# Four-layer attention and expert kernel on one core: a bias moved to GpSimd, two attention loops written in another order, rows numbered by tile, and offsets read without checks

## Chip, cores and metric

The kernel runs on one core of one Trainium2 chip. The metric is the device time of one execution in microseconds (us), shown as the median of several executions. TensorE multiplies matrices (PE in the profile, with PEld for its weight loads), VectorE (DVE), ScalarE (ACT) and GpSimd (POOL) work element by element, and SyncE (SP) issues most of the transfers. Each engine runs its own list of instructions in order and waits on semaphores for the others.

## What is computed

The input `x` has 4 batches of 256 tokens of 128 numbers (1024 tokens, 8 tiles of 128). Four layers follow each other, and each adds two branches to `x`: an attention to a context of 64 rows for each batch, then a network of experts. Each branch begins with a layer norm.

```python
def _L1_xattn_ref(values, keys, query, fm_w, fm_b, fc_w, fc_b):     # second attention
    v, k, q = (feature_map(x, fm_w, fm_b) for x in (v, k, q))       # [exp(z), exp(-z)] of each head
    scores = einsum('nqhd,nkhd->nhqk', q, k) / sqrt(EMBED)
    attn = softmax(scores, -1)
    ...
    return out @ fc_w.T + fc_b
def masked_softmax(scores, mask):                                   # third attention
    exp_scores = exp(clip(scores, -50.0, 50.0))
    ...
    return exp_scores / sum(exp_scores)
```

The experts differ by layer: in the first and second, each expert takes the tokens with its largest gates up to a capacity (320 and 128); in the third, every token is run through all 16 experts with two gates; in the fourth, each token goes to one of 8 experts.

## The kernel before, in words

Everything is one program of hand-written lists, one for each engine; no planner sets the order. The stages run one after the other: first attention (to 68 us of the profiled span), first experts (to 170), second attention (to 244), second experts (to 372), third attention (to 424), third experts, fourth attention (to 550), fourth experts (to the end).

**Second attention** (`attention1` of each engine) works batch by batch, two tiles of 128 tokens each. For one batch b PE turns the normalised tokens (`query`), makes the features (`features`), scores them row by row for the maxima (`row_scores`, L785; DVE's `maxima`, L1885, reads them out of banks 4 and 5), turns the maxima (`turn_max`), scores again with the keys on the partitions (`scores`), and after ACT's exponentials (L1476) makes the denominators (`sums`, L820, bank 7) and the weighted values (`values`, bank 6). DVE's `norm_out` (L1895) takes the reciprocal of bank 7 and multiplies bank 6 by it. PE's `project` (L840) multiplies by the output weights into bank 7 and adds the bias `fc_b` with a matrix product of one row, `ones_row` by `fcb_row` (L846). DVE's `residual` (L1904) adds bank 7 to `x`, and `batch_stats` (L1910) computes the statistics of the next layer norm. Bank 7 is thus used by `sums`, then by `project`, so `sums(b)` waits until `residual(b-1)` has read it (L822). PE's loop (L859) and DVE's loop (L1919) fix the order by hand.

**Third attention** (`attention2`) has the same shape with smaller pieces, and a `clip` on DVE (L1944) between the exponentials and `sums`. Ahead of it PE and ACT prepare the keys of the fourth attention (`keys3`). PE then waits for all of these (L936 to L938), runs 8 filler products (`keep_busy`, L1004) and begins with `turn(0)`; ACT loads the table of its exponential at L1514, behind `keys3`. `keep_busy` and `keep_half` are products of zeros into a bank that nobody reads.

**Rows.** Tokens go to experts through HBM: SP writes rows of `xn` (`rowd0`, `rowd`, `rowd3`), GpSimd gathers rows by index and scatters results by index (into `yd` in the first experts, added into `xd` and `xd_odd` in the second). Token 128 t + p (tile t, partition p) has row 8 p + t in these arrays, so the 8 tiles of a partition lie next to each other. `index_lists` (L2048) and `places` (L2097) work the row numbers out. Between the layers SP loads `yd` (L343) and `xd`, `xd_odd` (L366, L367) back, and DVE adds them (`add_choices`, `add_outputs1`).

**Second experts.** The capacity search (`search`, 10 rounds) runs on DVE and PE; beside its rounds PE and DVE compute a shared expert (`shared1_beside`). Its result is added to `x` after the search, in `add_shared1` (L2154), and only then SP stores `x` (L353) and loads the weights of expert 3 (L354).

**Fourth experts.** Each of 15 blocks of rows belongs to one expert; PE reads the offset of that expert's weights from the tile `eoff` into registers (L1157), checks each of the 15 values against its bounds, waits for weights and row numbers, runs 8 fillers (L1161) and then turns the first gathered block (L1168).

Of the kernel before, what the change touches and what calls it, by code (L numbers as in the profile page):

```python
# [43 lines left out]
def build(nc, x_in, ctxT, fside, qmask, aw0, aw1, fmT, fmb, fcb, aw2, aw3,  # L44
          wr0, wr1, wr2, wr3, fw0, fw1, fw2, fw3, sh1, sh2, out):
    with ExitStack() as ctx:
# [35 lines left out]
        ones_row = sb("ones_row", [1, P])  # L82
# [17 lines left out]
        fcb_row = sb("fcb_row", [1, D])  # L100
# [80 lines left out]
        tok8 = sb("tok8", [P, 1])  # L181
        tok16 = sb("tok16", [P, 1])
        tile_no = sb("tile_no", [P, T])
        tile_p1 = sb("tile_p1", [P, T])
# [22 lines left out]
        row_lo = sb("row_lo", [P, 20], I32)  # L207
# [87 lines left out]
        def _(sp):  # L295
# [11 lines left out]
            sp.dma_start(fcb_row[:, :], fcb.rearrange("(a e) -> a e", a=1)).then_inc(S("aw1_in"), 16)  # L307
# [21 lines left out]
            rowd0_t = rowd0.rearrange("(p t) c -> p t c", t=T)  # L329
# [16 lines left out]
            rowd_t = rowd.rearrange("(p t) c -> p t c", p=P)  # L346
            xd_t = xd.rearrange("(p t) d -> p t d", p=P)
# [15 lines left out]
            xd_odd_t = xd_odd.rearrange("(p t) d -> p t d", p=P)  # L363
# [14 lines left out]
            rowd3_t = rowd3.rearrange("(p t) c -> p t c", p=P)  # L378
# [8 lines left out]
        def _(pool):  # L387
# [19 lines left out]
            def later_constants():  # L407
# [5 lines left out]
                chain(pool.iota(tok8[:, :], pattern=[[1, 1]], base=0, channel_multiplier=T, allow_small_or_imprecise_dtypes=True))  # L413
                chain(pool.iota(tok16[:, :], pattern=[[1, 1]], base=0, channel_multiplier=2 * T, allow_small_or_imprecise_dtypes=True))
                chain(pool.iota(tile_no[:, :], pattern=[[1, T]], base=0, channel_multiplier=0, allow_small_or_imprecise_dtypes=True))
                chain(pool.iota(tile_p1[:, :], pattern=[[1, T]], base=1, channel_multiplier=0, allow_small_or_imprecise_dtypes=True))
# [4 lines left out]
                chain(pool.memset(ones_row[:, :], 1.0))  # L421
# [100 lines left out]
            for layer in range(4):  # L522
# [51 lines left out]
        def _(pe):  # L574
# [188 lines left out]
            def attention1():  # L763
                pe.wait_ge(S("y_in0"), 16)
# [54 lines left out]

                def sums(b):  # L820
                    if b >= 1:
                        pe.wait_ge(S("res2"), 2 * b)  # L822
# [36 lines left out]
                for b in range(-1, B):  # L859
# [6 lines left out]
                    if b >= 0:  # L866
                        project(b)
# [1547 lines left out]
```

## Time and profile before

| What | Value |
|---|---|
| median of 3 executions | 621.38 us (619.04 to 622.2) |
| profiled execution, its own time | 627.9 us |
| its span, first to last instruction | 626.2 us |
| granted clock of TensorE, mean | 0.898 |
| busy: PE, DVE, ACT, POOL | 489.6, 306.3, 182.4, 151.2 us |
| chain that ended last, by engine | PE 45%, DVE 25%, issue 14%, DMA 5%, ACT 5%, POOL 4% |

A row of the timeline gives the start of a group of instructions, its time, the engine, the line of the program, the operation with the tile written and the tile read, and in brackets how long the engine had been idle and what ended that. `x8` counts instructions; a 32-bit matrix product counts more than once. A granted clock of 1.00 is 2.4 GHz and 0.50 is 1.2 GHz.

### The profile page before, as it was taken

The page shows a single profiled execution, that of the slowest core. Times are in us where ns is not written, and L with a number is a line of the kernel's source. Part 1 is how long each engine was busy: PE and PEld are TensorE (multiplying, and loading weights), DVE is VectorE, ACT ScalarE, POOL GpSimd, SP SyncE. Part 2 cuts the span into 40 slices and gives each one's busy share as a digit, 9 for nine tenths or more (in the row PEclk, how much of TensorE's full clock was granted, in tenths as well). Part 3 has the DMA queues.
Part 4 walks back from the last instruction along what each step waited for, and adds up shares of the span by engine and source line. Part 5 has one row for each costly group of instructions (what it writes and reads, how often), then busy time and mean ns, then how long its engine had stood idle before and what let it go on. Part 6 is the DMA issues. An engine that isn't in the chain of part 4 may idle for free.

```text
span 626.2 us, 7686 instructions
## 1 busy us (share of the span) xinstructions
PE 489.6 (78%) x2724; PEld 300.1 (48%) x2724; DVE 306.3 (49%) x782; ACT 182.4 (29%) x375; POOL 151.2 (24%) x173
## 2 busy tenths in 40 slices
PE   5898875599588868675886979869999778765884
PEld 2577553377335535252444654534333346642662
DVE  3887666122354663775122224665444589651221
ACT  2544163144204210200233336412111234311331
POOL 5100100576510001001165551000000133205642
PEclk9988798699989986878699899977999999966998
DMA  7700200144310001001377642002001400022210
GB/s 226 255 1 1 68 4 1 35 125 163 130 58 2 1 0 35 5 1 43 111 206 217 191 89 70 1 1 108 13 26 39 167 11 2 1 67 75 56 30 1
DMA packets 26103, 41.22 MB, mean 66 GB/s; under 512 B 7188, under 2 KB 18845, under 8 KB 25938
## 3 DMA queue, kind: packets, MB, share of 16 engines
q1 hardware_dynamic: 20482, 33.17, 15.8%
q0 software_dynamic: 5296, 7.17, 5.6%
q8 instruction: 22, 0.36, 0.2%
q10 hardware_dynamic: 288, 0.39, 0.2%
q14 instruction: 15, 0.12, 0.1%
HBM read 33.80 MB, written 7.63 MB: 66 GB/s over the span
## 4 chain that ended last, share of the span: by engine, by line
PE 45%; DVE 25%; issue 14%; DMA 5%; ACT 5%; POOL 4%; POOLq 0%; SPq 0%; DVEq 0%; ACTq 0%
PE bank L1099 3%; PE bank L1053 3%; DMA xgr<-rows,idx 3%; PE bank L1061 3%; PE bank L1095 3%; PE bank L1103 3%; PE bank L1007 3%; DVE ind L2170 2%; DVE PT L1897 2%; PE bank L989 2%; PE bank L792 2%; PE bank L1271 2%; DVE mx L1807 2%; DVE rden L1821 2%; DVE lg L1810 2%
## 5 line engine op out<-in xcount | busy, mean ns | idle before, releaser
L459 POOL TENSOR_TENSOR rstd<-ve,neghalf 128x4 f32<-128x4 f32 (+1 forms) x11 | 15.0, 1368 | 245.4 <-DVE ve L1696 152.2
L1007 PE MATMUL bank<-zero_bf 128*128 128x512 bf16 x139 | 44.0, 472 | 15.9 <-issue 8.0
L2260 DVE SCALAR_TENSOR_TENSOR PT<-bank,xgr,sg 128x512 f32<-128x512 f32 x16 | 12.0, 751 | 54.6 <-ACT sg L1591 54.6
L1334 ACT ACTIVATE PT<-bank 128x512 f32<-128x512 f32 (+1 forms) x52 | 28.7, 579 | 32.8 <-PE bank L1282 21.9
L698 PE MATMUL bank<-A,xaT 128*128 128x512 f32 x64 | 32.4, 631 | 2.7 <-ACT xaT L1334 2.7
L1007 PEld LDWEIGHTS bank<-zero_bf 128*128 128x128 bf16 x139 | 15.5, 118 | 37.6 <-issue 22.1
L504 POOL DMA_INDIRECT xgr<-rows,idx x16 | 15.8, 985 | 54.8 <-DVE idx L2095 50.2
L2290 DVE TENSOR_TENSOR PT<-bank,sg 128x352 f32<-128x352 f32 x15 | 7.9, 525 | 41.3 <-ACT sg L1626 41.3
L482 POOL DMA_INDIRECT A<-rows,from_row x15 | 14.5, 964 | 48.8 <-DVE from_row L2081 44.6
L2213 DVE TENSOR_TENSOR PT<-bank,sg 128x512 f32<-128x512 f32 x16 | 11.1, 692 | 29.0 <-ACT sg L1540 29.0
L1432 ACT ACTIVATE pr<-lg 128x1024 f32<-128x1024 f32 x16 | 16.9, 1057 | 27.8 <-DVE lg L1810 27.8
L1053 PE MATMUL bank<-pr,wbig 128*128 128x320 f32 x64 | 24.3, 467 | 0.7 <-ACT pr L1334 0.7
L1540 ACT ACTIVATE sg<-bank 128x512 f32<-128x512 f32 x18 | 10.7, 597 | 44.7 <-PE bank L1099 44.6
L1061 PE MATMUL bank<-PT,wbig 128*128 128x320 f32 x64 | 22.7, 442 | 0.0
L538 POOL TENSOR_TENSOR pr<-pr,rden 128x1024 f32<-128x1024 f32 x8 | 15.2, 1902 | 28.7 <-DVE rden L1823 28.7
L488 POOL DMA_INDIRECT choices<-eo,to_row x20 | 19.7, 987 | 9.7 <-DVE eo L2221 5.2
L712 PE MATMUL bank<-ident,pr 128*128 128x128 f32 x128 | 18.5, 291 | 4.4 <-ACT pr L1432 2.7
L989 PE MATMUL bank<-ind,ones_bf 128*128 128x56 bf16 (+1 forms) x160 | 10.8, 216 | 12.9 <-DVE ind L2170 12.8
L1565 ACT ACTIVATE PT<-bank 128x320 f32<-128x320 f32 x32 | 14.0, 438 | 22.1 <-PE bank L1053 22.1
L567 POOL DMA_INDIRECT result<-lg,to_row x15 | 15.0, 1001 | 22.2 <-DVE lg L2295 16.2
L1334 ACT ACTIVATE pr<-bank 128x384 f32<-128x384 f32 (+1 forms) x23 | 10.5, 472 | 31.8 <-PE bank L1041 16.2
L989 PEld LDWEIGHTS bank<-ind,ones_bf 128*128 128x128 bf16 x160 | 7.9, 105 | 24.3 <-DVE ind L2170 24.2
(409 smaller groups left out, 1134.5 us busy)
## 6 DMA issues: line engine op xcount, KB each, us to landing
wbig<-in_fw SPq DMA_DIRECT2D x16, 768.0 KB, 4.5
wbig<-in_fw SPq DMA_DIRECT2D x8, 544.0 KB, 5.2
wbig<-in_fw SPq DMA_DIRECT2D x8, 512.0 KB, 3.4
wbig<-in_aw SPq DMA_DIRECT2D x1, 2048.0 KB, 11.0
rows<-xn SPq DMA_DIRECT2D x3, 512.0 KB, 3.5
wbig<-in_fw SPq DMA_DIRECT2D x8, 192.0 KB, 2.4
choices<-rowpad SPq DMA_DIRECT2D x1, 1024.0 KB, 15.8
lg<-choices SPq DMA_DIRECT2D x2, 512.0 KB, 4.6
```

The costliest lines, as they stand in the source:

```text
L488: pool.indirect_dma_start(yd, bass.IndirectOffsetOnAxis(to_row[:, 5 * p + k:5 * p + k + 1], 0), eo0[:, 5 * (p % 2) + k, :], None, bounds_c ...
L698: mm = pe.matmul(bank[2 * j + c][:, :], xaT[:, j, :], A[:, b, 8 * c:8 * c + 8, :].rearrange("p h k -> p (h k)"), start=True, stop=True)
L712: mm = pe.transpose(bank[4 + half][:, q * P:(q + 1) * P], pr[:, j, 2 * c:2 * c + 2, :].rearrange("p h k -> p (h k)"), ident[:, :])
L989: mm = pe.matmul(bank[4][:, 0:7 * e], ones_bf[:, :], ind[:, t, 0:7 * e], start=(t == 0), stop=(t == T - 1))
L1007: pe.matmul(bank[free][:, :], zero_bf[:, 0:P], zero_bf[:, :], start=True, stop=True)
L1053: pe.matmul(bank[s % 2][:, 0:CAP[0]], wring[:, e % 4, m * P:(m + 1) * P], xgT0[:, (e // 2) % 2, cols], start=True, stop=True).then_inc(S(" ...
L1061: pe.matmul(bank[6 + e % 2][:, 0:CAP[0]], wring[:, e % 4, 512 + m * P:512 + (m + 1) * P], hh[:, s % 4, 0:CAP[0]], start=(m == 0), stop=(m ...
L1095: pe.matmul(bank[2 * r][:, :], wg, xnT[:, cols], start=True, stop=True)
L1099: pe.matmul(bank[2 * r + 1][:, :], wu, xnT[:, cols], start=True, stop=True).then_inc(S("gu2"), 1)
L1103: pe.matmul(bank[6 + q % 2][:, :], wd, hh[:, q % 2, :], start=False, stop=False, skip_group_check=True).then_inc(S("down2"), 1)
L1334: return act.activation(dst, src, ACT.Copy)
L1432: act.activation(pr[:, j], lg[:, j], ACT.Exp, scale=(1.0 if layer == 0 else SCALE[layer])).then_inc(S("at_p"), 1)
```

## The change

1. The bias of the second attention is loaded to all 128 partitions (`fcb_all`), and GpSimd adds it to `x`, tile by tile, once DVE has read the tile for the layer norm; the product with one row and `ones_row` go. `residual` also waits for these additions (semaphore `biased`).
2. In the second attention the last batch has banks of its own: `sums(3)` writes bank 4 and `project(3)` bank 5, so `sums(3)` no longer waits for `residual(2)`, and it stands ahead of `project(2)`, with 2 fillers between. DVE's loop is written in another order (below).
3. In the third attention ACT's table load moves ahead of the preparation, PE waits for less ahead of `turn(0)` and runs 6 fillers instead of 8, the last two batches get 4 fillers ahead of `project`, and DVE's loop is written in another order (below).
4. Rows are numbered by tile: token 128 t + p has row 128 t + p. All loads and stores of these rows then move single rows of 512 bytes, where some moved runs of 4 or 8 rows; the load of `yd` becomes 4 transfers in place of 2. Some index arithmetic falls away: two operations on `from_row` in the first experts, one product in the second.
5. The shared expert's result is added to `x` in the last two rounds of the search, so that the store of `x` and the load of expert 3's weights come before the gathers; its products stand a round or two earlier.
6. The 15 offsets of the fourth experts are read into registers without the check of bounds.

DVE in the second attention, from the maxima of batch 2 to the reciprocal of batch 2 (`mx` are maxima, `st` and `mv` statistics, `PT` holds the normalised tokens, reciprocals and results). Before:

```order
L1891 TENSOR_REDUCE mx<-bank 128x2x4 x4
L1682 BN_STATS st<-x 128x6
L1683 BN_AGGR mv<-st 128x2
L1682 BN_STATS st<-x 128x6
L1683 BN_AGGR mv<-st 128x2
L1882 TENSOR_SCALAR PT<-x,mv,rstd 128x128 x2
L1897 RECIPROCAL PT<-bank 128x512
L1902 TENSOR_TENSOR PT<-bank,PT 128x512
L1908 TENSOR_TENSOR x<-bank,x 128x128 x2
```

and of the change:

```order
L1899 TENSOR_REDUCE mx<-bank 128x2x4 x4
L1905 RECIPROCAL PT<-bank 128x512
L1910 TENSOR_TENSOR PT<-bank,PT 128x512
L1690 BN_STATS st<-x 128x6
L1691 BN_AGGR mv<-st 128x2
L1690 BN_STATS st<-x 128x6
L1691 BN_AGGR mv<-st 128x2
L1917 TENSOR_TENSOR x<-bank,x 128x128 x2
```

The statistics and the layer norm (`TENSOR_SCALAR`) stood between the maxima and the reciprocal; now the reciprocal follows the maxima at once, the statistics stand behind the multiplication, and the layer norm of a later batch is done earlier.

PE at the end of the second attention, from the last denominators on (`ones1` makes denominators, `aw1_sb` are the output weights, `zero_bf` the fillers). Before:

```order
L845 MATMUL bank7<-aw1_sb,PT 128x128 x2
L846 MATMUL bank7<-fcb_row,ones_row 128x128
L845 MATMUL bank7<-aw1_sb,PT 128x128 x2
L846 MATMUL bank7<-fcb_row,ones_row 128x128
L827 MATMUL bank7<-pr,ones1 32x256 x8
```

and of the change:

```order
L831 MATMUL bank4<-pr,ones1 32x256 x8
L1014 MATMUL bank5<-zero_bf 128x512 x2
L849 MATMUL bank7<-aw1_sb,PT 128x128 x4
...
L849 MATMUL bank5<-aw1_sb,PT 128x128 x4
```

The last denominators stood behind the projection of batch 2 and in its bank; they now stand ahead of it in bank 4.

DVE in the third attention, one batch between two reciprocals (`lg` and `pr` hold the exponentials that are clipped, `qm` is the query mask). Before:

```order
L1951 RECIPROCAL PT<-bank 128x256
L1956 TENSOR_TENSOR PT<-bank,PT 128x256
L1682 BN_STATS st<-x 128x6
L1683 BN_AGGR mv<-st 128x2
L1682 BN_STATS st<-x 128x6
L1683 BN_AGGR mv<-st 128x2
L1946 TENSOR_SCALAR lg<-lg 128x1024 x2
L1962 SCALAR_TENSOR_TENSOR x<-bank,qm,x 128x128 x2
L1951 RECIPROCAL PT<-bank 128x256
```

and of the change:

```order
L1965 RECIPROCAL PT<-bank 128x256
L1970 TENSOR_TENSOR PT<-bank,PT 128x256
L1960 TENSOR_SCALAR lg<-lg 128x1024 x2
L1976 SCALAR_TENSOR_TENSOR x<-bank,qm,x 128x128 x2
L1690 BN_STATS st<-x 128x6
L1691 BN_AGGR mv<-st 128x2
L1690 BN_STATS st<-x 128x6
L1691 BN_AGGR mv<-st 128x2
L1965 RECIPROCAL PT<-bank 128x256
```

The statistics stood ahead of the clip; they now stand behind the residual, while PE makes the next denominators.

```diff
+        fcb_all = sb("fcb_all", [P, D])
-            rowd0_t = rowd0.rearrange("(p t) c -> p t c", t=T)
+            rowd0_t = rowd0.rearrange("(t p) c -> p t c", p=P)
...
-                sp.dma_start(ysum[:, :, 4 * h:4 * h + 4, :], yd.rearrange("(p c t) d -> p c t d", c=2, t=T)[:, :, 4 * h:4 * h + 4, :]
-                             ).then_inc(S(f"y_in{h}"), 16)
+                for c in range(2):
+                    sp.dma_start(ysum[:, c, 4 * h:4 * h + 4, :],
+                                 yd[c * TOK + h * HALF:c * TOK + (h + 1) * HALF, :].rearrange("(t p) d -> p t d", p=P)
+                                 ).then_inc(S(f"y_in{h}"), 16)
...
                     rsqrt(2 * layer)
+                    if layer == 1:
+                        pool.wait_ge(S("aw1_in"), 64)
+                        for t in range(T):
+                            pool.wait_ge(S("xb2"), t + 1)
+                            pool.tensor_tensor(out=x[:, t, :], in0=x[:, t, :], in1=fcb_all[:, :], op=ALU.add).then_inc(S("biased"), 1)
...
                 def sums(b):
-                    if b >= 1:
+                    if 1 <= b < B - 1:
                         pe.wait_ge(S("res2"), 2 * b)
...
+                    if b == B - 2:
+                        sums(b + 1)
+                        keep_busy(2, 5)
                     if b >= 0:
                         project(b)
...
-                pe.wait_ge(S("projT"), 16 + 4)
+                pe.wait_ge(S("projT"), 20 + 8)
+                keep_busy(6, 3)
+                turn(0)
                 pe.wait_ge(S("a_sb"), 22 + 8)
-                pe.wait_ge(S("x_in"), 48)
-                keep_busy(8, 6)
-                turn(0)
...
                     if b + 2 < B:
                         queries(b + 2)
+                    else:
+                        keep_busy(4, 4)
                     project(b)
...
                 _, base = nc.values_load_multi_w_load_instructions(eoff[0:1, 0:BLOCKS], engines=(mybir.EngineType.PE,),
-                                                                   min_val=0, max_val=7 * F3_UNIT)
+                                                                   min_val=0, max_val=7 * F3_UNIT,
+                                                                   skip_runtime_bounds_check_because=
+                                                                   "eoff is min(count, 7) * F3_UNIT with a count of at least 0")
...
-                if i < 6:
-                    up(1 + i // 2, i % 2)
-                else:
-                    down(2 * i - 12)
-                    down(2 * i - 11)
+                for s, which in (((1, 0),), ((1, 1),), ((2, 0),), ((2, 1),), ((3, 0),), ((3, 1),), (), (), (), ())[i]:
+                    up(s, which)
+                for t in ((), (), (), (), (0,), (1,), (2, 3), (4, 5), (6, 7), ())[i]:
+                    down(t)
...
                 if layer == 2:
+                    act.activation(table_try[:, :], neghalf[:, 0:1], ACT.Exp)
                     act.wait_ge(S("attn_done"), 2)
...
                 def residual(b):
                     dve.wait_ge(S("y2_mm"), b + 1)
+                    dve.wait_ge(S("biased"), 2 * b + 2)
...
-                for b in range(B):
-                    if b + 1 < B:
-                        maxima(b + 1)
+                norm_x(2)
+                for b in range(B - 1):
+                    maxima(b + 1)
+                    norm_out(b)
+                    if b + 3 < B:
+                        norm_x(b + 3)
                     if b >= 1:
                         batch_stats(b - 1)
-                    if b + 2 < B:
-                        norm_x(b + 2)
-                    norm_out(b)
-                    residual(b)
+                    if b + 1 < B - 1:
+                        residual(b)
+                norm_out(B - 1)
+                residual(B - 2)
+                batch_stats(B - 2)
+                residual(B - 1)
                 batch_stats(B - 1)
...
-                    dve.tensor_scalar(from_row[:, :], to_row[:, :], 2 * T * (P - 1), 1, ALU.bitwise_and, ALU.logical_shift_right)
-                    chain(dve.tensor_scalar(row_lo[:, :], to_row[:, :], T - 1, None, ALU.bitwise_and))
-                    dve.tensor_tensor(from_row[:, :], from_row[:, :], row_lo[:, :], ALU.bitwise_or).then_inc(S("idx"), 1)
+                    dve.tensor_scalar(from_row[:, :], to_row[:, :], TOK - 1, None, ALU.bitwise_and).then_inc(S("idx"), 1)
```

## Rows read from the trace of the kernel before

**Rows 1.** Timeline of DVE and PE in the second attention, batch 1 of 4.
```profile
207.91 1.29 DVE L1891 TENSOR_REDUCE mx<-bank 128x8 f32<-128x512 f32 x2 [1.22 <-PE bank L792]
209.12 0.28 DVE L1682 BATCH_NORM_STATS2 st<-x 128x6 f32<-128x128 f32 x1
...
210.20 0.60 DVE L1882 TENSOR_SCALAR PT<-x,mv,rstd 128x128 f32<-128x128 f32 x2
...
210.72 3.35 DVE L1897 RECIPROCAL PT<-bank 128x512 f32<-128x512 f32 x1
...
213.05 1.13 PE L781 MATMUL bank<-kblk,fm 128*128 128x256 f32 x4
...
214.10 0.69 DVE L1902 TENSOR_TENSOR PT<-bank,PT 128x512 f32<-128x512 f32 x1
...
215.49 0.48 PE L846 MATMUL bank<-fcb_row,ones_row 1*128 1x128 f32 x2
...
216.96 1.13 PE L792 MATMUL bank<-A,kblk 64*128 64x256 f32 x8
```
**Rows 2.** Timeline of the end of the second attention, batch 3.
```profile
224.95 2.06 ACT L1480 ACTIVATE pr<-bank 128x512 f32<-128x512 f32 x4 [2.08 <-PE bank L815]
...
229.86 1.94 PE L827 MATMUL bank<-pr,ones 128*32 128x256 f32 x16 [0.58 <-DVE x L1908]
...
231.93 3.36 DVE L1897 RECIPROCAL PT<-bank 128x512 f32<-128x512 f32 x1 [1.04 <-PE bank L827]
...
236.07 1.22 PE L845 MATMUL bank<-aw_sb,PT 128*128 128x128 f32 x4 [2.96 <-DVE PT L1902]
...
239.92 0.49 DVE L1908 TENSOR_TENSOR x<-bank,x 128x128 f32<-128x128 f32 x2 [3.91 <-PE bank L846]
...
242.06 1.64 POOL L459 TENSOR_TENSOR rstd<-ve,neghalf 128x8 f32<-128x8 f32 x1 [59.56 <-DVE ve L1696]
```
**Rows 3.** Windows there: busy time and instructions of five engines, clock, DMA share, GB/s.
```profile
230.00:232.00 2.00, 2.00 (x21) 0.85 (x22) 0.86 (x5) 0.00 (x0) 0.00 (x0) 0.50 0.00 0
```
**Rows 4.** GpSimd's products in the fourth attention, a group of the page.
```profile
L538 POOL TENSOR_TENSOR pr<-pr,rden 128x1024 f32<-128x1024 f32 x8 | 15.2, 1902 | 28.7 <-DVE rden L1823 28.7
```
**Rows 5.** Timeline of the third attention.
```profile
386.45 1.28 ACT L1514 ACT_TABLE_LOAD   x1
...
386.53 1.89 PE L1007 MATMUL bank<-zero_bf 128*128 128x512 bf16 x8 [1.30 <-issue]
...
397.19 1.76 DVE L1951 RECIPROCAL PT<-bank 128x256 f32<-128x256 f32 x1 [2.33 <-PE bank L916]
...
412.60 1.30 DVE L1946 TENSOR_SCALAR pr<-pr 128x1024 f32<-128x1024 f32 x2
...
416.56 1.76 DVE L1951 RECIPROCAL PT<-bank 128x256 f32<-128x256 f32 x1 [2.14 <-PE bank L916]
```
**Rows 6.** Line 1157 on PE's queue: duration ns min/median/max, first and last start.
```profile
L1157 PEldq FUSED_REGOPS  x15: 146/146/165, 564.9 to 568.9; - x15
...
L1157 PEldq TENSOR_LOAD <-eoff x1: 1766/1766/1766, 563.1 to 563.1; - x1
```
**Rows 7.** Timeline behind it, and the first gather.
```profile
564.35 1.07 POOL L556 DMA_INDIRECT Vb<-rows,from_row  x1 [15.03 <-DVE from_row L2133]
...
569.27 3.57 PE L1007 MATMUL bank<-zero_bf 128*128 128x512 bf16 x8 [6.65 <-issue]
```
**Rows 8.** DMA issues of the page: count, KB each, median us to landing.
```profile
lg<-choices SPq DMA_DIRECT2D x2, 512.0 KB, 4.6
x<-in_x_in SPq DMA_DIRECT2D x2, 256.0 KB, 3.9
...
xgr<-rows,idx POOLq DMA_INDIRECT x16, 3.7
...
Vb<-rows,from_row POOLq DMA_INDIRECT x15, 3.0
```
**Rows 9.** Chain of waits in order of time, second experts, the first gather.
```profile
293.92 4.11 DMA xgr<-rows,idx
```

More of the change, by code:

```diff
@@ L818, in scores, with sum_bank, out_bank @@
                                 mm.then_inc(S("s2_mm"), 1)
+                def sum_bank(b):
+                    return 4 if b == B - 1 else 7
+                def out_bank(b):
+                    return 5 if b == B - 1 else 7
                 def sums(b):
-                    if b >= 1:
+                    if 1 <= b < B - 1:
                         pe.wait_ge(S("res2"), 2 * b)
@@ L1252, in experts1 @@
                 pe.wait_ge(S("num_t"), 2)
-                for t in range(T):
+                for t in range(1, T):
                     mm = pe.matmul(out, ab(a_num[1], t), ab(large[1], t), start=False, stop=(t == T - 1))
@@ L1544, in experts0 @@
                 for g in range(2):
-                    ins = act.activation(b_num[:, :, g, 0], small[0][:, :, 4 * g:4 * g + 4, :], ACT.Copy, scale=tok16[:, 0:1])
+                    ins = act.activation(b_num[:, :, g, 0], small[0][:, :, 4 * g:4 * g + 4, :], ACT.Copy, scale=tok_p1[:, 0:1])
                 ins.then_inc(S("b_p"), 1)
@@ L1578, in experts1 @@
                 act.wait_ge(S("small"), 2)
-                act.activation(a_num[0], small[1], ACT.Copy, scale=tok8[:, 0:1]).then_inc(S("a_p"), 1)
+                act.activation(a_num[0], small[1], ACT.Copy, scale=tok_p1[:, 0:1]).then_inc(S("a_p"), 1)
                 def turned_in(e):
@@ L1896, in norm_out @@
                     dve.wait_ge(S("o2_mm"), 2 * b + 1)
-                    dve.reciprocal(rd1, bank[7][:, :].rearrange("p (c q) -> p c q", c=2)).then_inc(S("rd2"), 1)
+                    dve.reciprocal(rd1, bank[4 if b == B - 1 else 7][:, :].rearrange("p (c q) -> p c q", c=2)).then_inc(S("rd2"), 1)
                     dve.wait_ge(S("rd2"), b + 1)
@@ L1973, in attention2 @@
                 half_variances(1)
+                clip(0)
+                norm_x(2)
+                norm_x(3)
                 for b in range(B):
-                    clip(b)
-                    if b >= 1:
-                        residual(b - 1)
-                    if b + 2 < B:
-                        norm_x(b + 2)
                     norm_out(b)
-                    if b >= 1:
-                        batch_stats(b - 1)
-                residual(B - 1)
-                batch_stats(B - 1)
+                    if b + 1 < B:
+                        clip(b + 1)
+                    residual(b)
+                    batch_stats(b)
             def ev(t, layer):
@@ L2061, in index_lists @@
                     one_hots(large[0], hi, 24).then_inc(S("large"), 1)
[L2062 to L2063 removed]
+                    chain(dve.scalar_tensor_tensor(out=ev(tile_of, 0), in0=ev(second, 0), scalar=float(TOK),
+                                                   in1=tile128[:, :].unsqueeze(2).broadcast_to([P, T, 8]), op0=ALU.mult, op1=ALU.add))
                     dve.wait_ge(S("small"), 1)
@@ L2146, in shared1_beside @@
             def shared1_beside(i):
-                if i % 2:
-                    s = i // 2
-                    if s == 4:
-                        return
-                    dve.wait_ge(S("sg1"), s + 1)
-                    dve.tensor_tensor(hh[:, s, :], bank[2 * (s % 2) + 1][:, :], sg[:, s % 2, :], ALU.mult).then_inc(S("h1"), 1)
-            def add_shared1():
-                for c in range(2):
+                if i >= 8:
+                    c = i - 8
                     dve.wait_ge(S("down1"), c + 1)
```

61 lines of the change are left out of this document (25 added, 36 removed).

## Prediction, made before the changed kernel was run

> **What bounds the kernel now.** I read the chain of waits first: PE and DVE share it in turns, so an engine's total says little and each stage is read by the wait that ends last in it. Four stages are touched by more than a relabelling, and I read their timelines.
>
> In the second attention, batch 1 [rows 1], DVE is the slow link: when its maxima are done (the last two start at 207.91, done by 209.1) it first takes statistics of an older batch (209.12 to 210.20) and a layer norm (0.60), and only at 210.72 begins the reciprocal of 3.35 and the product of 0.69. PE's projection waits for these and ends at 216.96, where the scores for the next maxima start. At the end [rows 2] PE's last denominators (229.86) wait 0.58 for DVE's residual, though the exponentials they need were done at 224.95 + 2.06 = 227.0; the last reciprocal follows at 231.93 and the projection at 236.07. From 230 to 232 the granted clock is 0.50, the 1.2 GHz level [rows 3], after PE had waited for DVE; the projection's first pair of products (1.22) runs at the same level.
>
> In the third attention [rows 5] PE idles 1.30 before its 8 fillers, and ACT's table load begins at 386.45. From the first reciprocal, 397.19, to the fourth, 416.56, three batches take 19.4, or 6.5 each, of which a reciprocal is 1.76 and a clip 1.30. In the fourth experts [rows 6, 7] PE reads the offsets (1.77 from 563.1) and then checks 15 of them from 564.9 to about 569.1, while the first gather, issued at 564.35, is already on its way; the fillers of 3.57 start only at 569.27.
>
> **Second attention: -9.0 us.** Bias products go: two of some 0.4 in each batch [rows 1] (line 846, one at 215.49, its like ahead of it), 0.85 a batch, all on the path. Batch 0 gains this and 0.1, as no statistics stood there: -1.0. In batch 1 the reciprocal starts at 209.1 in place of 210.72, and the product ends 1.6 earlier. But something else is late next: PE's features of the following batch (213.05 + 1.13 = 214.2 [rows 1]) stand ahead of the projection; they had lost some 0.6 to the same layer norm, so they end near 213.6, and the projection starts there and not at 214.85. That is -1.2, with the bias -2.05, together -3.0 when the last maxima are done. In the last batch the denominators wait for the exponentials alone: 227.0 - 3.0 = 224.0, and 0.7 to 1.2 for the products that stand behind the last of them, so the last reciprocal starts near 224.9 where it was 231.93 [rows 2]: -7.0. DVE is free then: its third reciprocal, product and statistics end at about 224.1. Behind it come 3.36 + 0.69, to 229.0. Residual and statistics of batch 2 (1.6) now stand there on DVE, beside the last projection, which takes 1.3 at 2.4 GHz or 2.3 at 1.2 GHz (before, with the bias: from 236.07 to the residual at 239.92). The last residual and statistics (1.9 with the variance) follow, and `rstd` starts at 232.7 to 233.4 in place of 242.06 [rows 2]. Between -8.7 and -9.4; I take -9.0. The worse bound: the last values product now stands behind `project(2)`; with all of these at 1.2 GHz it ends near 230.3 and the gain is -6.5.
>
> GpSimd's 8 additions are costed at nothing. The trace has none of that shape: 1902 ns for 1024 columns [rows 4] make 0.24 for 128; from above, its slowest small operation takes 1.64 [rows 2]. A batch's two tiles are free for them when its layer norm is done, a reciprocal and a projection (3.35 + 0.69 + 1.3) or more ahead of its residual; two at 1.64 would still fit. The cover is the reciprocals; without it the cost would be two additions a batch, 0.5 to 3.3. Behind them on POOL stands only the next `rstd`.
>
> **Third attention: -5.2 us.** The table load moves to where ACT waits for the second experts' last product. PE idles 1.30 to 386.53 and then runs 8 fillers of 0.24 [rows 5]; 6 fillers from 385.23 end near 386.5, so `turn(0)` starts 1.7 earlier. In the loop the statistics leave the path: a batch is then reciprocal 1.76, product 0.4, and clip to next reciprocal, 416.56 - 412.60 = 3.96 in the last batch at 1.2 GHz [rows 5], some 3.1 where the denominators run at 2.4 GHz (they lose 0.9 by the clock, half of the 1.94 in rows 2). So 5.2 to 5.3; the first batch keeps 0.3 for a turn on PE. Three make 15.9 in place of 19.4: -3.5. Bounds: -4.3 if the last denominators stay at 1.2 GHz, -5.8 if the last projection too runs at 2.4 GHz, for which the new fillers are there.
>
> **Offsets: -4.2 us.** The read of 1.77 stays; the 15 checks (564.9 to 569.1 [rows 6]) go. The fillers then run from about 564.95 to 568.5 at the speed of rows 7, and the first gather is there before, at 564.35 + 3.0 = 567.4 [rows 7, 8]. Bounds: -4.0, and -5.2 where the fillers run at 2.4 GHz and the gather ends the wait.
>
> **Experts' row numbers and shared result: -0.9 us together.** Two index operations in the first experts and one product in the second go, each on the path: -0.4 (0 to -0.6). The first gather of the second experts takes 4.11 [rows 9] beside the store of `x` and a load of 768 KB; with these some 15 us earlier, I take the 3.0 of rows 8: -1.1, from 0 to -1.5. The two additions of the shared result take no time where they go: DVE waits there for PE's counts for about as long as one takes. The shared expert's products come a round earlier, in rounds where PE is at 1.2 GHz: +0.3 (0 to +0.6). `yd` is loaded by four transfers of 256 KB in single rows. Two such transfers (`x<-in_x_in`, 3.9, the second issued 0.5 later) against 512 KB in longer runs (4.6 in the median of both) [rows 8]: +0.3, from -0.7 (both as fast as the quicker one) to +0.9. The store of `x` and the layer-3 loads have slack.
>
> The Trainium skill, "DMA: Bandwidth & Descriptors", section "Anatomy of one DMA — SWDGE (gpsimd) path", gives each transfer a fixed cost of about 2.0 us besides its bytes; were the two halves served one after the other, 5.2 would stand against 3.2 for one, by that estimate +2.0 in place of +0.3 and a sum of -17.6. The trace speaks against it: two such transfers overlap, at 3.9 in the median [rows 8].
>
> **Sum.** -9.0 - 5.2 - 4.2 - 0.4 - 1.1 + 0.3 + 0.3 = **-19.3 us**. The profiled execution took 627.9 (span 626.2 and 1.7 around it), so 608.6 in its terms. It is 6.5 above the median of the runs, 621.38; with the same difference taken off, the forecast is **602.1 us**.
>
> **Rivals.**
> 1. *Half clock at both ends.* PE still waits for DVE in the last batches, and rows 3 show 1.2 GHz behind such a wait; fillers speak against. Then -6.5 and -4.3, the sum -15.9: 605.5 us. Chance 0.2.
> 2. *More comes along.* The first products of the stages behind the two attentions run at 2.4 GHz, or the 12 later gathers of the second experts meet fewer loads: 3 to 5 more, 598 us. For it: the fillers; against: such stages begin behind the same wait for DVE as before. Chance 0.15.
> 3. *Slower: gathers of the second experts.* Rows by tile change the addresses of every gather and every added row. There a gather stands on POOL behind the scatter of an earlier expert, and PE waits for gathers already; median landing is 3.7 [rows 8]. Each us more on the 12 gathers that stand so costs 12. From 1.9 us more each, 22.8, the gains are gone and the kernel ends above: 624.9 us. Nothing in the trace prefers one order of rows (the addresses of one gather lie closer together now), so chance 0.03. A milder form, 1 us each, ends at 614: 0.05.
> 4. *No change.* The three large terms fall on separate stages; none can hide the other, and losing one still leaves over 10. For no change all would have to fail: 0.03.
>
> **Numbers.** The forecast itself (598 to 606) gets 0.54. From the bounds the sum lies between -23.2 and -13.3, 598.2 to 608.1; with rival 2 below and part of the milder form of 3 above, the range is 596 to 610. A measurement here can tell 0.5%, 3.1 us, from no change: faster 0.94, within 0.5% 0.03, slower 0.03.
>
> **What would show it.** In the changed profile: no statistics between maxima and reciprocal in the second attention, reciprocals 10.7 apart at first, the last right behind the exponentials, and `rstd` 9 earlier against the stage's start; a third attention shorter by 5, with `turn(0)` 1.7 earlier; no checks behind the read of offsets and fillers at once; the first gather of the second experts near 3.0. Wrong would be: GpSimd's additions named as what the residual waits for, the `yd` load above 5, longer waits of PE for gathers in the second experts, or the last projections at 1.2 GHz.

## The result, and the profile of the changed kernel

The changed kernel takes 595.13 us in the median of 10 executions, the kernel before 622.26 in the median of 10 on the same chip; the ratio is 0.9574, 95% interval 0.955 to 0.9599. It is faster by 4.3%, some 26.5 us. Forecast were 19.3 us less, 602.1, with a range from 596.0: right in sign and in most of its steps, but too small. Ratios leave out executions that ran in a slow state (here one of the ten, 1115.78; in the second experiment the profiled one, 607.89), medians do not. The profiled execution of the changed kernel took 596.11 (span 594.3), that of before 627.9 (span 626.2), so the two profiles differ by 31.9, some 5 more than the times do.

Where the 31.9 lie, between events that both profiles have. The forecast of a stage stands beside it.

| From | To | before | after | difference | forecast |
|---|---|---|---|---|---|
| start | fillers of the second attention | 174.31 | 173.06 | -1.25 | 0 |
| these fillers | `rstd` behind it | 67.75 | 57.95 | -9.8 | -9.0 |
| `rstd` | first gather, second experts | 51.86 | 50.06 | -1.8 | +0.2 |
| this gather | first added rows | 16.77 | 11.63 | -5.1 | -1.1 |
| first added rows | last added rows | 62.44 | 57.12 | -5.3 | 0 |
| last added rows | `rstd` behind the third attention | 49.29 | 43.68 | -5.6 | -5.2 |
| this `rstd` | first gather, fourth experts | 141.93 | 142.83 | +0.9 | 0 |
| this gather | end of the span | 61.85 | 57.97 | -3.9 | -4.2 |

Three of the four large stages come out near the forecast. The second experts give 12.2 in three pieces where some 1 was forecast. The first and the seventh row say little: in the experiments whose code there is that of the changed kernel, these two stretches take 169.9 to 175.0 and 140.7 to 143.1.

**Second attention.** The chain of waits of the changed kernel at its end (start, us, what):

```profile
215.74 1.04 PE bank L840 x16
...
220.08 0.59 ACT pr L1489
220.71 2.53 PE bank L831 x16
223.34 3.37 DVE PT L1905
226.76 0.57 issue
227.34 0.49 DVE x L1917 x2
...
228.94 0.50 DVE x L1917 x2
...
231.01 1.66 POOL rstd L452
```

The denominators (L831) now follow ACT's exponentials, and the reciprocal follows them; DVE's residual of batch 2 is no longer ahead of them, as it was in [rows 2]. The last reciprocal starts at 223.34 (forecast 224.9), `rstd` at 231.01 (forecast 232.7 to 233.4), against 231.93 and 242.06 in [rows 2]. DVE's timeline has the reciprocals at 196.52, 206.75 and 216.98, 10.2 apart where 10.7 was forecast. The projection runs at 2.4 GHz. GpSimd's additions, in its timeline:

```profile
181.34 1.69 POOL L532 TENSOR_TENSOR x<-x,fcb_all 128x128 f32<-128x128 f32 x4
186.75 0.90 POOL L532 TENSOR_TENSOR x<-x,fcb_all 128x128 f32<-128x128 f32 x2 [3.71 <-DVE PT L1890]
200.93 0.90 POOL L532 TENSOR_TENSOR x<-x,fcb_all 128x128 f32<-128x128 f32 x2 [13.28 <-DVE PT L1890]
```

Two take 0.90, between the bounds of 0.24 and 1.64 for one. The last are done at 201.83, and the residual that needs them stands at 228.94: no one waits for them.

**Third attention.** DVE's timeline, the four reciprocals [rows 5]:

```profile
372.08 1.76 DVE L1965 RECIPROCAL PT<-bank 128x256 f32<-128x256 f32 x1 [1.81 <-PE bank L922]
...
377.65 1.76 DVE L1965 RECIPROCAL PT<-bank 128x256 f32<-128x256 f32 x1 [0.53 <-PE bank L922]
...
388.21 1.76 DVE L1965 RECIPROCAL PT<-bank 128x256 f32<-128x256 f32 x1 [0.25 <-PE bank L922]
```

From the first to the fourth 16.1, forecast 15.9. The idle time ahead of the last is 0.25, where it was 2.14 [rows 5]. The first `turn` starts 13.3 after the last added rows, where it was 15.1: 1.8 earlier, forecast 1.7.

**Offsets.** The first gather of the fourth experts in GpSimd's timeline, and the fillers in PE's [rows 7]:

```profile
536.33 1.07 POOL L554 DMA_INDIRECT Vb<-rows,from_row  x1 [15.03 <-DVE from_row L2143]
```
```profile
536.97 3.57 PE L1014 MATMUL bank<-zero_bf 128*128 128x512 bf16 x8 [2.37 <-DVE to_row L2146]
```

The fillers start 0.64 after the gather's issue, in place of 4.92.

**Second experts.** PE's timeline of the kernel before, from the index products to the first expert, and then of the changed kernel:

```profile
287.72 1.89 PE L1251 MATMUL bank<-kblk 128*128 128x256 bf16 x8 [2.60 <-DVE kblk L2056]
...
292.73 1.89 PE L1007 MATMUL bank<-zero_bf 128*128 128x512 bf16 x8
298.08 0.48 PE L1264 MATMUL bank<-ident,xgr 128*128 128x128 f32 x1 [3.46 <-DMA xgr<-rows,idx]
299.01 2.04 PE L1271 MATMUL bank<-wbig,xgT 128*128 128x512 f32 x2 [0.46 <-ACT xgT L1334]
300.85 1.91 PE L1274 MATMUL bank<-wbig,xgT 128*128 128x512 f32 x2
```
```profile
276.10 1.14 PE L1259 MATMUL bank<-kblk 128*128 128x256 bf16 x8 [0.49 <-DVE kblk L2068]
...
279.87 1.89 PE L1014 MATMUL bank<-zero_bf 128*128 128x512 bf16 x8
283.70 0.33 PE L1272 MATMUL bank<-ident,xgr 128*128 128x128 f32 x1 [1.94 <-DMA xgr<-rows,idx]
284.49 1.10 PE L1279 MATMUL bank<-wbig,xgT 128*128 128x512 f32 x2 [0.46 <-ACT xgT L1342]
285.42 1.02 PE L1282 MATMUL bank<-wbig,xgT 128*128 128x512 f32 x2
```

The idle time of PE ahead of the first gathered rows falls from 3.46 to 1.94, as the gather lands after 2.59 where it took 4.11 [rows 9]. That part was forecast. What was not: before, the products behind the idle time run at 1.2 GHz (2.04 and 1.91), and now at 2.4 (1.10 and 1.02). The reason that the gather is shorter stands in SyncE's queue; of the kernel before and of the changed one:

```profile
294.31 0.34 SPq L353 DMA_DIRECT2D residual<-x  x1
294.70 0.43 SPq L317 DMA_DIRECT2D wbig<-in_fw  x1
```
```profile
267.37 0.36 SPq L350 DMA_DIRECT2D residual<-x  x1
```

The store of `x` left 0.39 behind the issue of the gather (293.92), with a load of 768 KB behind it; now it leaves 13.7 ahead of it.

### The profile page after: what moved, and what is told of

Read it like the earlier page. It is cut to its first block, busy times and chain, and to the rows that moved or that the text cites. A ratio compares the mean times of both kernels' runs of the same rounds, so it can differ in the third digit from the quotient of the medians.

```text
span 594.3 us, 7641 instructions
## 1 busy us (share of the span) xinstructions
PE 473.9 (80%) x2715; PEld 291.3 (49%) x2715; DVE 305.7 (51%) x779; ACT 182.4 (31%) x375; POOL 154.1 (26%) x177
## 4 chain that ended last, share of the span: by engine, by line
PE 47%; DVE 23%; issue 14%; ACT 6%; DMA 5%; POOL 4%; POOLq 0%; SPq 0%; DVEq 0%; ACTq 0%
PE bank L1060 3%; PE bank L1106 3%; PE bank L1068 3%; PE bank L1102 3%; PE bank L1110 3%; PE bank L1014 3%; DVE ind L2177 2%; PE bank L790 2%; DMA xgr<-rows,idx 2%; DVE mx L1815 2%; PE bank L996 2%; PE bank L1183 2%; DVE rden L1829 2%; DVE lg L1818 2%; PE bank L980 2%
## 5 line engine op out<-in xcount | busy, mean ns | idle before, releaser
L452 POOL TENSOR_TENSOR rstd<-ve,neghalf 128x4 f32<-128x4 f32 (+1 forms) x11 | 15.1, 1369 | 210.4 <-DVE ve L1704 116.5
L1014 PE MATMUL bank<-zero_bf 128*128 128x512 bf16 x147 | 45.4, 461 | 10.0 <-DMA lg<-choices 6.8
L1342 ACT ACTIVATE PT<-bank 128x512 f32<-128x512 f32 (+1 forms) x52 | 28.6, 579 | 31.9 <-PE bank L1290 21.3
L996 PE MATMUL bank<-ind,ones_bf 128*128 128x56 bf16 (+1 forms) x160 | 10.0, 207 | 13.7 <-DVE ind L2177 13.6
L2237 DVE COPY yT<-bank 128x320 f32<-128x320 f32 x8 | 3.9, 492 | 32.0 <-PE bank L1068 32.0
```

The lines of the kernel that those rows point to most:

```text
L996: mm = pe.matmul(bank[4][:, 0:7 * e], ones_bf[:, :], ind[:, t, 0:7 * e], start=(t == 0), stop=(t == T - 1))
L1014: pe.matmul(bank[free][:, :], zero_bf[:, 0:P], zero_bf[:, :], start=True, stop=True)
L1342: return act.activation(dst, src, ACT.Copy)
```

## Experiments

Theory A: the second experts gain more than forecast because the shared result is added early; the first gather is shorter, and with it the idle time of PE, and so the clock of the first experts stays at 2.4 GHz. Theory B: rows by tile shorten gathers and added rows. Theory C: the second attention's new end sets the clock of what follows. Each kernel is the changed one with one edit, and is timed against the kernel before on its chip. Differences below are its ratio less 0.9574, times 622; by the intervals each is uncertain by 3 to 4 us.

**1. Rows by partition again.** Numbering, index arithmetic, stores and loads as before the change. A piece of the edit:

```diff
-            rowd_t = rowd.rearrange("(t p) c -> p t c", p=P)
-            xd_t = xd.rearrange("(t p) d -> p t d", p=P)
+            rowd_t = rowd.rearrange("(p t) c -> p t c", p=P)
+            xd_t = xd.rearrange("(p t) d -> p t d", p=P)
```

> The changed kernel with rows numbered by partition again (the index arithmetic, the row layouts of the stores, yd in two loads of 512 KB), all else as changed; the changed kernel is at 595.1. Theory A (the second experts gain some 8 us more than forecast through the early shared result: a shorter first gather and a clock that stays at 2.4 GHz): the row order gives only the forecast 0.4 less 0.3, so 595 to 597, first gather still 2.6, first products of the experts at 2.4 GHz. Theory B (rows by tile shorten the gathers and the added rows of the experts): 599 to 604, and longer waits of PE for gathers within the experts.

Measured: 597.29, ratio 0.9601 (0.9557 to 0.9646): +1.7, not told apart from nothing. The first gather takes 2.55 and the products behind it run at 2.4 GHz. Theory B has at most a small part. The load of `yd`, by two transfers here and by four in the changed kernel (DMA issues of the two, median us to landing last):

```profile
lg<-choices SPq DMA_DIRECT2D x2, 512.0 KB, 5.1
```
```profile
lg<-choices SPq DMA_DIRECT2D x4, 256.0 KB, 3.8
```

So the four transfers are the faster ones; PE idles 7.66 before the fillers here and 7.13 in the kernel before, 6.76 in the changed kernel. My +0.3 for them had the wrong sign.

**2. Shared result late again.** The products in their old rounds, the additions behind the search:

```diff
-                for s, which in (((1, 0),), ((1, 1),), ((2, 0),), ((2, 1),), ((3, 0),), ((3, 1),), (), (), (), ())[i]:
-                    up(s, which)
-                for t in ((), (), (), (), (0,), (1,), (2, 3), (4, 5), (6, 7), ())[i]:
-                    down(t)
+                if i < 6:
+                    up(1 + i // 2, i % 2)
+                else:
+                    down(2 * i - 12)
+                    down(2 * i - 11)
...
+                add_shared1()
                 hidden(0)
```

> The changed kernel with the shared result added behind the search again and the shared expert's products in their old rounds; the changed kernel is at 595.1. Theory A: first gather back near 4.1, a longer idle PE in front of it, the first two experts' products at 1.2 GHz, 600 to 604. Theory B: the forecast term alone, 1.1 less 0.3, so 595 to 597. Theory C (what counts is how the clock stood when the stage began, an effect of the second attention): also 595 to 597.

Measured: 604.89, ratio 0.9669 (0.9613 to 0.9725): +5.9. The first gather takes 4.17, PE idles 3.52 before it, and the first added rows leave 17.1 after the gather, against 11.6 in the changed kernel and 16.8 before. Theory A; rows by tile and the new second attention are both in this kernel and don't keep the clock up. The profiled execution, 607.89, is the longest of the six; the fifth experiment has the same gather, idle time and clock in a profile near its median.

**3. Second attention as before.** Bias, banks and both loops; pieces of the edit:

```diff
                         for c in range(2):
-                            mm = pe.matmul(y, ob1[b % 2][:, c, k * P:(k + 1) * P], aw1_sb[:, c, :], start=(c == 0), stop=(c == 1))
+                            pe.matmul(y, ob1[b % 2][:, c, k * P:(k + 1) * P], aw1_sb[:, c, :], start=(c == 0), stop=False)
+                        mm = pe.matmul(y, ones_row[:, :], fcb_row[:, :], start=False, stop=True)
...
-                    if b == B - 2:
-                        sums(b + 1)
-                        keep_busy(2, 5)
```

> The changed kernel with the second attention as before (bias by PE, last batch in the old banks, old loop on DVE and PE). The forecast's term is 9.0, so 604 if the second experts don't care; the profiles of before and after differ by 9.8 over that stage. Theory C (the clock of the search and of the second experts hangs on this stage): 607 to 612, with products of the search's tail and of the first experts at 1.2 GHz.

Measured: 607.04, ratio 0.9751 (0.9708 to 0.9794): +11.0. From the fillers to `rstd` 67.46 where it is 57.95: the stage itself gives 9.5. Behind it the second experts are as in the changed kernel (gather 2.52, PE idle 1.87, first added rows 11.55 after the gather), all at 2.4 GHz. So theory C falls, though the time touches the edge of its range.

**4. Third attention as before.** The table load and DVE's loop go back too; a piece of the edit:

```diff
-                pe.wait_ge(S("projT"), 20 + 8)
-                keep_busy(6, 3)
-                turn(0)
+                pe.wait_ge(S("projT"), 16 + 4)
                 pe.wait_ge(S("a_sb"), 22 + 8)
+                pe.wait_ge(S("x_in"), 48)
+                keep_busy(8, 6)
+                turn(0)
```

> The changed kernel with the third attention as before (old loop, eight fillers, the table load inside). Forecast's term: 5.2, so 600.3 (599.4 to 600.9). If the stages behind it care for how it ends, 602 or more.

Measured: 601.29, ratio 0.9642 (0.9599 to 0.9684): +4.2. In the profile the stage takes 48.9 from the last added rows to `rstd`, 5.2 more. The reciprocals are 19.4 apart in all, as in [rows 5].

**5. Only the additions late.** The products keep their new rounds; DVE adds the shared result behind the search. Pieces of the edit; the call of `add_shared1` stands ahead of the experts:

```diff
-                if i >= 8:
-                    c = i - 8
-                    dve.wait_ge(S("down1"), c + 1)
...
+            def add_shared1():
+                for c in range(2):
+                    dve.wait_ge(S("down1"), c + 1)
```

> The changed kernel with only DVE's two additions of the shared result behind the search again; the shared expert's products stay in their new rounds. Theory A1 (the late store of x and the load of 768 KB beside the first gather do it): the first gather near 4, PE idle some 3.4 before it, the first two experts' products at 1.2 GHz, first addition of rows 17 after the first gather as in the run with the shared part undone, and 600 to 604. Theory A2 (the new rounds of the products do it, through the clock at the search's end): 595 to 597, index products at 2.4 GHz (1.1 and 0.9).

Measured: 601.38, ratio 0.9639 (0.9594 to 0.9684): +4.0. PE's timeline, from the fillers at the search's end on:

```profile
269.60 4.43 PE L1014 MATMUL bank<-zero_bf 128*128 128x512 bf16 x10
274.51 1.18 PE L1259 MATMUL bank<-kblk 128*128 128x256 bf16 x8 [0.49 <-DVE kblk L2068]
275.65 0.94 PE L1262 MATMUL bank<-kblk,lg 128*128 128x256 bf16 x7
...
283.99 0.33 PE L1272 MATMUL bank<-ident,xgr 128*128 128x128 f32 x1 [3.81 <-DMA xgr<-rows,idx]
284.77 1.76 PE L1279 MATMUL bank<-wbig,xgT 128*128 128x512 f32 x2 [0.46 <-ACT xgT L1342]
286.33 1.92 PE L1282 MATMUL bank<-wbig,xgT 128*128 128x512 f32 x2
```

The same place in the second experiment, where the products are in their old rounds:

```profile
272.99 2.10 PE L1014 MATMUL bank<-zero_bf 128*128 128x512 bf16 x9
277.68 1.81 PE L1260 MATMUL bank<-kblk 128*128 128x256 bf16 x8 [2.59 <-DVE kblk L2069]
279.29 1.70 PE L1263 MATMUL bank<-kblk,lg 128*128 128x256 bf16 x7
```

Both parts have a share. With the late additions the gather takes 4.46 and the first expert falls to 1.2 GHz (added rows 15.0 after the gather, +3.4). The new rounds act ahead of the gather: PE has less to do at the search's end, the granted clock falls to 0.50 there, and the ten fillers last 4.43. They leave 0.49 of idle time where 2.59 was, and the index products behind them run at 2.4 GHz (0.94) where the second experiment has 1.70. From the first product behind the search (the sums of `above`) to the gather it is 12.3 here and in the changed kernel, 13.3 in the second experiment and before: the new rounds give 1.0. Behind the gather the second experiment takes 2.1 more than this one; why is not shown.

**6. The idle time filled.** The second experiment with more fillers ahead of the first gathered rows:

```diff
-                keep_busy(8, 0)
+                keep_busy(18, 0)
```

> The kernel of the second experiment (shared result added late, first gather of 4.0) with 18 fillers in place of 8 before the first gather of the second experts, some 4.3 against 1.9, so that PE idles about 1.2 and not 3.5 there. If it is the idle PE that puts the first experts' products at 1.2 GHz: they run at 1.02 in place of 1.7 to 2.05, first addition near 13.5 after the first gather in place of 17.1, and 3 to 4 less than the second experiment's 604.9. If the transfer itself or the stage's place in time decides: 603 to 606.

```profile
281.28 4.05 PE L1014 MATMUL bank<-zero_bf 128*128 128x512 bf16 x18
286.66 0.33 PE L1273 MATMUL bank<-ident,xgr 128*128 128x128 f32 x1 [1.33 <-DMA xgr<-rows,idx]
287.45 1.10 PE L1280 MATMUL bank<-wbig,xgT 128*128 128x512 f32 x2 [0.46 <-ACT xgT L1343]
288.38 1.02 PE L1283 MATMUL bank<-wbig,xgT 128*128 128x512 f32 x2
```

The gather still takes 4.14, yet the first products run at 2.4 GHz, and the first added rows leave 13.2 after it, 3.9 less. The median is 599.47, ratio 0.9638 (0.9598 to 0.9678); by the ratios alone, 0.9669 and 0.9638, this is not told apart from the second experiment, so the verdict rests on these rows.

**7. The idle time opened.** The changed kernel with fewer fillers at the same place:

```diff
-                keep_busy(8, 0)
+                keep_busy(2, 0)
```

> The changed kernel with 2 fillers in place of 8 before the first gather of the second experts: the gather stays at 2.6, and PE idles some 3.4 before it in place of 1.9. If the idle PE is what costs: the first two experts at 1.2 GHz, first addition 15 to 16 after the first gather in place of 11.6, 599 to 600. If the transfers beside the gather cost by themselves: 595, and first products at 1.1 and 1.02.

```profile
278.70 0.59 PE L1014 MATMUL bank<-zero_bf 128*128 128x512 bf16 x2
282.52 0.48 PE L1272 MATMUL bank<-ident,xgr 128*128 128x128 f32 x1 [3.23 <-DMA xgr<-rows,idx]
283.46 2.05 PE L1279 MATMUL bank<-wbig,xgT 128*128 128x512 f32 x2 [0.46 <-ACT xgT L1342]
285.30 1.91 PE L1282 MATMUL bank<-wbig,xgT 128*128 128x512 f32 x2
```

Median 600.72, ratio 0.9647 (0.9611 to 0.9682): +4.5. The gather is as short as in the changed kernel, 2.58, and still the first two experts run at 1.2 GHz and the first added rows leave 15.3 after it, +3.7. So at this place the idle PE costs, through its clock, and not only the transfers beside the gather; these cost by the 1.5 that they lengthen the gather. The two sizes, 1.5 for the gather and 3.7 for the clock, make 5.2, against the 5.1 of the table. The profiled execution, 596.46, is the shortest of the six, so the verdict rests on these rows and the median, not on its span.

**8. The checks back.** The reason to skip them is left out of the read of the offsets.

```diff
-                                                                   min_val=0, max_val=7 * F3_UNIT,
-                                                                   skip_runtime_bounds_check_because=
-                                                                   "eoff is min(count, 7) * F3_UNIT with a count of at least 0")
+                                                                   min_val=0, max_val=7 * F3_UNIT)
```

> The changed kernel with the checks of the 15 block offsets back. Forecast's term: 4.2 (4.0 to 5.2), so 599.3 (599.1 to 600.3). Rival: the fillers behind the checks then run at 2.4 GHz and give part of it back, 597 to 598.

Measured: 601.15, ratio 0.9655 (0.9617 to 0.9692): +5.0. The fillers start 4.92 after the first gather's issue, as before, and end at the same speed:

```profile
540.95 3.57 PE L1014 MATMUL bank<-zero_bf 128*128 128x512 bf16 x8 [6.65 <-issue]
```

From the gather to the end 61.8, against 58.0: 3.8 in the profile.

**9 and 10. Second attention, loop and bias apart.** One kernel has the old loop and banks with the bias on GpSimd, the other the new loop with the bias as PE's products. A piece of each edit:

```diff
-                    if b + 2 < B:
+                    if b + 1 < B:
                         sums(b + 1)
```
```diff
+                        mm = pe.matmul(y, ones_row[:, :], fcb_row[:, :], start=False, stop=True)
...
-                    dve.wait_ge(S("biased"), 2 * b + 2)
```

> The changed kernel with the second attention's old loop and banks on PE and DVE, but the bias still added by GpSimd. By the forecast the loop and the banks carry about 6 of the second attention's term and the bias about 3: 601 here. If the loop carries all of the 9.8 that the stage gave (the bias products hidden by other waits): 606, and the run with the bias alone undone at 595 to 596.

> The changed kernel with the bias added by PE's products again, the new loop and banks kept. Two products of 0.42 in each of four batches: by the forecast 3 more, 598. If PE's part of a batch is hidden by DVE or ACT in the new loop: 595 to 596. If the new loop is bound by PE in all batches and the last projection runs at 1.2 GHz: 599 to 600.

Measured: the old loop 604.05, ratio 0.9686 (0.9646 to 0.9726), +7.0; the old bias 599.65, ratio 0.963 (0.9592 to 0.9667), +3.5. In the profiles the stage takes 63.26 and 60.51 against 57.95, so 5.3 and 2.6; together 7.9, where undoing both gives 9.5. The forecast's split of 6 and 3 holds within that.

The old-loop run also shows how far the middle of the second experts wanders in unchanged code: a window of it there, and one of about the same place in the changed kernel (the clock is the third number from the end):

```profile
324.00:340.00 16.00, 14.58 (x72) 9.83 (x72) 3.14 (x7) 5.30 (x12) 10.03 (x8) 0.93 0.72 224
```
```profile
321.00:335.00 14.00, 12.72 (x63) 7.63 (x61) 3.58 (x7) 5.01 (x12) 9.48 (x8) 1.00 0.87 250
```

From the first to the last added rows it takes 64.3 at a mean clock of 0.95, the changed kernel 57.1 at 1.00, with the same instructions and the same row order. The other kernels with early additions lie between 57.7 and 59.5. The kernel before takes 62.4 at 0.97 and the second experiment 61.7 at 0.97, so a lower clock goes with the longer times, but not always: the eighth experiment has 59.3 at 0.97. The cause is not shown.

**11. More fillers.** What the sixth and seventh experiment say, used at four other places: behind the attentions and ahead of the first gather of the first experts.

```diff
-                    keep_busy(8, 3)
+                    keep_busy((12, 20, 20, 15)[layer], 3)
...
-                keep_busy(8, 0)
+                keep_busy(18, 0)
```

> The changed kernel with more fillers where PE idles before a stage: 12, 20, 20 and 15 in place of 8 behind the four attentions, and 18 in place of 8 before the first gather of the first experts. If idle PE sets the clock of what follows, the routers' products behind the second and third attention run at 2.4 GHz (L980 1.8 in place of 3.2 to 3.5, the first shared products 1.9 shorter each) and the first experts' first products too: 2 to 4 at each of the four places, 583 to 590. Rival: the fillers start at 1.2 GHz, last longer than the idle time and hold the products up: 595 to 600.

Measured: 592.71, ratio 0.9497 (0.9454 to 0.9541), whose interval lies below that of the changed kernel, 0.955 to 0.9599: 4.8 less. It beats both kernels, by less than expected. PE's timeline behind the third attention, and behind the second:

```profile
393.65 4.48 PE L1014 MATMUL bank<-zero_bf 128*128 128x512 bf16 x20
398.27 2.04 PE L973 MATMUL bank<-ident,xn 128*128 128x128 f32 x8
400.14 1.92 PE L980 MATMUL bank<-wr_sb,xnT 128*128 128x16 f32 x16
```
```profile
228.64 4.48 PE L1014 MATMUL bank<-zero_bf 128*128 128x512 bf16 x20
233.35 2.03 PE L973 MATMUL bank<-ident,xn 128*128 128x128 f32 x8 [0.24 <-DVE xn L2018]
235.22 2.58 PE L980 MATMUL bank<-wr_sb,xnT 128*128 128x16 f32 x16
237.64 3.76 PE L1223 MATMUL bank<-xnT,sh_sb 128*128 128x512 f32 x4
```

Behind the third attention the router runs at 2.4 GHz, 1.92 where the changed kernel has 3.53, and the stretch to the next `rstd` is 3.5 shorter, 69.5 where the other runs have 71.7 to 73.2. The stretch from the fourth `rstd` to its first gather is 1.7 shorter, and that from the first experts' gather to the second attention's fillers 2.0; the products there run at 2.4 GHz too (router 1.91 where it was 3.51, first products 1.31 where it was 2.47), but other runs without these fillers take as little as 15.3 and 58.1 for these stretches, where this one takes 14.9 and 58.2, so their share is not resolved. Behind the second attention the same fillers don't help: with only 0.24 of idle time left the clock falls within the router (2.58), and the shared products take 3.76 as in the changed kernel. Why there and not behind the third is not settled.

## Why the forecast was right in sign and too small

- *Second attention, -9.0.* Right: 9.8 between the profiles, 9.5 by undoing it in the profile, 11.0 ± 3 in time. The mechanism is as forecast, statistics out of the path, the last sums behind the exponentials alone, bias off PE. PE's features held the projection up by 0.3 behind DVE's product and not by as much as I took (batches 10.2 and not 10.7 apart).
- *Third attention, -5.2.* Right: 5.6 between the profiles, 5.2 by undoing it in the profile, 4.2 ± 3 in time; 16.1 for three batches against 15.9.
- *Offsets, -4.2.* Right: 3.9 and 3.8 in the profiles, 5.0 ± 3 in time.
- *GpSimd's additions at nothing.* Right: 0.45 each, done 27 ahead of the last use.
- *`yd` load, +0.3.* Wrong in sign: 3.8 in the median against 4.6 before and 5.1 in the first experiment, PE's wait 0.4 and 0.9 shorter, around the best bound of -0.7. The Trainium skill, "DMA: Bandwidth & Descriptors", section "Anatomy of one DMA — SWDGE (gpsimd) path", gives a transfer of that path a fixed cost of about 2.0 us. The +2.0 was an estimate from that for transfers served one after the other; these four, which leave SyncE's queue and not GpSimd's, are issued within 2.03 and land 3.8 after their issue in the median, so they overlap and the estimate does not hold here.
- *Index operations, -0.4.* Not resolved: undoing the whole row order costs 1.7 ± 3.
- **The step that failed** is the term "Experts' row numbers and shared result", -0.9, and in it the first gather, -1.1 from 4.11 to 3.0. The gather fell to 2.59, by 1.5, the best bound. But I counted the transfer alone, and put the clock of a stage's first products into the second rival, tied to the two attentions and at a chance of 0.15. In the runs the landing of this gather sets how long PE idles, and the idle time the clock of the next one or two experts: 3.7 with the idle time alone opened, 3.9 with it alone filled. In the same term the products' new rounds, +0.3 in the forecast, gave 1.0 by the clock of the index products. Undoing the shared part costs 5.9 ± 4 where my terms for it make 0.8. The trace had the rows for it: 1.2 GHz behind an idle PE, in [rows 3] beside the projection and, unread by me, at 287.72 behind the idle 2.60 and at 299.01 behind the idle 3.46.
- *The range.* 595.13 lies 0.9 below its end. It was set by the best bounds of the single terms (598.2) and by the second rival (598), hardly by the two together.

By undoing each part alone the sum is 11.0 + 4.2 + 5.0 + 5.9 + 1.7 = 27.8, against 26.5 measured. The five uncertainties together are some 10, so a part of a few us could still be missing or counted twice. The 5.3 between first and last added rows is not shown to be the change's: unchanged code took 57.1 to 64.3 there, and its cause stays open.

## To carry to other kernels

A wait of PE can have two prices: its length, and the clock of the products behind it (here 1.5 and 3.7 at the first gather). When a transfer or an addition moves, look at what PE does in the wait that becomes shorter or longer, and read the next products' times at either level. To tell the two prices apart, fill the wait with products that nobody reads, or take such products away, and leave the transfer alone.

## What the runs showed of the hardware

- An idle time of 3.2 to 3.8 ahead of the first gathered rows was followed by products at 1.2 GHz in every run that had one (before, experiments 2, 5 and 7), and one of 1.3 to 1.9 by 2.4 GHz (the changed kernel, 1, 3 and 6), whatever the gather took. Ahead of the index products the same: 1.2 GHz behind 2.60 (before) and 2.59 (experiment 2), 2.4 GHz behind 0.49 (the changed kernel and 5). But idle time is not the whole rule: behind the second attention the clock fell with 0.24 of it.
- The clock of the same code differs between runs: from first to last added rows its mean is 0.95 in the old-loop run and 1.00 in the changed kernel, and over the whole program it is 0.917 to 0.927 in those executions of the changed kernel that took 594 to 599. The Trainium skill, "TensorE: Matmul & The Clock Gate", section "What's actually happening", says that the point at which the clock changes varies from run to run of one kernel; the means of the changed kernel vary between its runs too, though they don't show the point itself.
- The load of 512 KB for half of the tokens took 3.8 to land in the median as two transfers of 256 KB with rows of 512 bytes, and 4.6 (before) and 5.1 (experiment 1) as one transfer in longer runs.
